# A separate scale and separate memory for the first head pair's weights, and heads in contiguous rows, in a fused attention kernel

### Which function is being tuned?

```python
x = L0_attn_x                                   # 1 x 2048 x 128, float32
xn = _layernorm(x, axis=-1)
x = x + attention0(xn) + ffn0(xn)
xn = _layernorm(x, axis=-1)
x = x + attention1(xn) + ffn1(xn)

def attention0(x):                              # 16 heads of 64, causal
    q = einsum('bsd,qd->bsq', x, wq)            # heads out of 1024 rows of wq
    kv_latent = einsum('bsd,ld->bsl', x, w_kv_down)
    k, v = kv_latent @ w_k_up.T, kv_latent @ w_v_up.T
    q, k = (a * cos + _rotate_half(a) * sin for a in (q, k))
    probs = softmax(q @ k.T / sqrt(64) + causal)
    return (probs @ v) @ wo.T
```

### What does the change do?

The weights of the first pair (192 of 1,536 columns) are loaded first, get a scale of their own, and WQ gets memory of its own instead of lying in PR. The other seven pairs' weights are loaded after the rotary tables; their maxima, scales and splits are taken between the rope works, with ScalarE in place of GpSimd for the scaling. The host reorders the weight rows so that a head's 64 rows lie side by side, so each copy out of SG is one DMA where there were two. The first row of maxima (`mrow`) is sent ahead of the second head's copies, the first scores are put after pieces 12, 16 and 20 instead of 21, 22 and 23, and `latent_to_model` goes from the pieces of maxima into the rope works. The transposed copy XNT by ScalarE goes away; VectorE reads PSUM instead.

```diff
-SCORES_AFTER = AHEAD * PER_SLOT - 5
+SCORES_AFTER = (12, 16, 20)
-MODEL_AFTER = (2, 5)
+MODEL_AFTER = (13, 15)
+REST_MAX_AFTER, REST_TURN_AFTER, REST_SPREAD_AFTER = (3, 5), 6, 7
+        WQ = sb("WQ", [P, WCOLS])
-        WQ = RAW[:, 0:WCOLS]
-        WKU = RAW[:, WCOLS:2 * WCOLS]
+        WKU = RAW[:, PBUF * 2 * CH - WCOLS:]
...
# SyncE
-            sp.dma_start(WQ[:, :], wqT).then_inc(w_in[0], 16)
+            sp.dma_start(first_block(WQ), first_block(wqT)).then_inc(w_in[0], 16)
             for half in range(2):
-                sp.dma_start(WKU[half * L:half * L + L, :], wkT).then_inc(w_in[1], 16)
+                sp.dma_start(first_block(WKU)[half * L:half * L + L, :], first_block(wkT)).then_inc(w_in[0], 16)
             for half in range(2):
...
+            sp.dma_start(WQ[:, WB:], wqT[:, WB:]).then_inc(w_in[1], 16)
+            for half in range(2):
+                sp.dma_start(WKU[half * L:half * L + L, WB:], wkT[:, WB:]).then_inc(w_in[2], 16)
...
             sp.wait_ge(high_ready, NCH)
+            sp.dma_start(QS[0:HD, 0, :], SG[0:HD, 0, :]).then_inc(first_stack, 16)
             sp.wait_ge(low_ready, NCH)
-            for at, of in STACKS[0]:
-                for low in range(2):
-                    sp.dma_start(QS[HD * low + at:HD * low + at + HD // 2, 0, :], SG[of:of + HD // 2, low, :])\
-                        .then_inc(first_stack, 16)
-            for at, of in STACKS[0]:
-                sp.dma_start(QM[at:at + HD // 2, 0, :], SG[of:of + HD // 2, 0, :]).then_inc(first_low, 16)
-            sp.wait_ge(high_ready, NCH + 2)
-            first_keys(0, first_stack)
+            sp.dma_start(QS[HD:P, 0, :], SG[0:HD, 1, :]).then_inc(first_stack, 16)
+            for c in range(2):
+                sp.wait_ge(high_ready, NCH + c + 1)
+                first_keys(slice(c * CH, (c + 1) * CH), first_quarter[c])
+            sp.dma_start(QM[0:HD, 0, :], SG[0:HD, 0, :]).then_inc(first_low, 16)
             sp.wait_ge(high_ready, 2 * NCH)
-            first_keys(1, second_half)
+            first_keys(slice(2 * CH, S), second_half)
+            mrow(0, 0)
             sp.wait_ge(low_ready, 2 * NCH)
-            for at, of in STACKS[0]:
-                sp.dma_start(KL[at:at + HD // 2, 0, :], SG[of:of + HD // 2, 3, :]).then_inc(first_low, 16)
+            sp.dma_start(KL[0:HD, 0, :], SG[0:HD, 3, :]).then_inc(first_low, 16)
             stack(0, 1, 0)
+            mrow(0, 1)
             stack(0, 1, 1)
-            mrow(0, 0)
-            mrow(0, 1)
             mrow(0, 2)
...
# VectorE: maxima of the first pair alone; the rest after rope works 3 and 5
+            v.wait_ge(w_in[0], 48)
+            v.tensor_reduce(AM[:, 0:1], first_block(WQ), AX.X, ALU.max, apply_absolute_value=True)
+            v.tensor_reduce(AM[:, 2:3], first_block(WKU), AX.X, ALU.max, apply_absolute_value=True).then_inc(am_ready, 1)
-            v.wait_ge(w_in[0], 16)
-            v.tensor_reduce(AM[:, 0:1], WQ[:, :], AX.X, ALU.max, apply_absolute_value=True)
-            v.wait_ge(w_in[1], 32)
-            v.tensor_reduce(AM[:, 2:3], WKU[:, :], AX.X, ALU.max, apply_absolute_value=True).then_inc(am_ready, 1)
+            def rest_max(k):
+                v.wait_ge(w_in[k + 1], 16 + 16 * k)
+                last = v.tensor_reduce(AM[:, 6 + k:7 + k], (WQ, WKU)[k][:, WB:], AX.X, ALU.max, apply_absolute_value=True)
...
# ScalarE: the rest of the weights, between the third and the fourth high part of the queries
+            def rest_weights():
+                act.wait_ge(iv_ready, 2)
+                for k, raw, hi in ((1, WKU, WKH), (0, WQ, WQH)):
+                    for s in range(2):
+                        last = act.activation(rounded_rows(hi, 1, PAIRS, s), raw_rows(raw, 1, PAIRS, s), ACT.Copy,
+                                              scale=IV[:, 6 + k:7 + k])
+                    last.then_inc(w_rounded, 1)
+                for n, (k, raw) in enumerate(((1, WKU), (0, WQ))):
+                    act.wait_ge(w_rounded, n + 1)
+                    act.activation(raw[:, WB:], raw[:, WB:], ACT.Copy, scale=IV[:, 6 + k:7 + k]).then_inc(w_high, 1)
...
+                if k == NCH - 1:
+                    rest_weights()
                 high(*divmod(k, NCH), k, 0, RB0)
...
# GpSimd
-                pool.tensor_scalar(raw[:, WB:WCOLS], raw[:, WB:WCOLS], IV[:, 2 * k:2 * k + 1], None, ALU.mult)\
-                    .then_inc(w_scaled, 1)
-                pool.tensor_tensor(lo[:, WB:WCOLS], raw[:, WB:WCOLS], hi[:, WB:WCOLS], ALU.subtract).then_inc(w_low, 1)
+            for k in range(ROPES):
+                low(*divmod(k, NCH), k, 0, RB0)
+                if k == NCH - 1:
+                    rest_low(1, 1)
+                if k == NCH:
+                    rest_low(0, 2)
```

More of the change, by code:

```diff
@@ L41 @@
 WCOLS = PAIRS * WB
-STACKS = tuple(tuple((j * (HD // 2), (2 * j + slot) * (HD // 2)) for j in range(2)) for slot in range(2))
 PBUF = 4
@@ L175, in build @@
         SIN = sb("SIN", [P, S])
[L177 to L180, removed]
+        WQ = sb("WQ", [P, WCOLS])
+        WQH = sb("WQH", [P, PAIRS * 2 * P], F16)
+        WQL = sb("WQL", [P, PAIRS * 2 * P], F16)
+        WKH = sb("WKH", [P, PAIRS * 2 * P], F16)
+        WKL = sb("WKL", [P, PAIRS * 2 * P], F16)
         GGH = sb("GGH", [P, PAIRS * D], F16)
@@ L206, in build @@
         RD2 = sb("RD2", [P, NT])
-        AM = sb("AM", [P, 6])
-        AMX = sb("AMX", [P, 3])
+        AM = sb("AM", [P, 8])
+        AMX = sb("AMX", [P, 4])
         GM = sb("GM", [P, 2])
         ZM = sb("ZM", [P, NCH])
[L211 to L214, removed]
+        DG = sb("DG", [3, 4, 3])
+        AMG = sb("AMG", [P, 8])
+        EX = sb("EX", [P, 8])
+        IV = sb("IV", [P, 8])
         ONES = sb("ONES", [P, P])
@@ L220, in build @@
         SC = sb("SC", [P, 8])
+        SX = sb("SX", [P, 4])
         TC = sb("TC", [P, 16])
@@ L262, in build @@
         (C_B1, C_B2, C_B3, C_B4, G_B1, G_B2, G_B3, AR, SIGN, GAMMA, BETA) = range(11)
-        x_in, w_in = [sem(f"x_in{c}") for c in range(NCH)], [sem("wq_in"), sem("wk_in")]
+        x_in, w_in = [sem(f"x_in{c}") for c in range(NCH)], [sem("first_w_in"), sem("wq_in"), sem("wk_in")]
         m_in, rest_in = sem("m_in"), sem("rest_in")
@@ L316, in build, with raw_rows, rounded_rows @@
         block = ctx.enter_context(nc.Block())
+        def raw_rows(w, a, b, swapped):
+            return w[:, a * WB:b * WB].rearrange("p (r h c) -> p r h c", h=2, c=WB // 2)\
+                [:, :, :, swapped * (HD // 2):swapped * (HD // 2) + HD]
+        def rounded_rows(w, a, b, swapped):
+            return w[:, a * 2 * P:b * 2 * P].rearrange("p (r s h c) -> p r s h c", s=2, h=2, c=HD)[:, :, swapped, :, :]
         def first_block(w):
@@ L350, in bank_read @@
             if kind == "peak":
-                return dg_ready, a + 2
+                return dg_ready, a + 3
             if kind == "spread":
@@ L386, in stack @@
                     sp.wait_ge(scores_ready, 2 * ((pair_ - 1) * SLOTS + (slot + 1) * UNITS))
-                for at, of in STACKS[slot]:
-                    sp.dma_start(QS[at:at + HD // 2, slot, cs], SG[of:of + HD // 2, 0, cs]).then_inc(stacked[slot][half], 16)
-                    for low in range(2):
-                        sp.dma_start(KK[HD * low + at:HD * low + at + HD // 2, slot, cs], SG[of:of + HD // 2, 2, cs])\
-                            .then_inc(stacked[slot][half], 16)
-                sp.wait_ge(low_ready, n)
[L393 to L398, removed]
+                rows_ = slice(HD * slot, HD * slot + HD)
+                sp.dma_start(QS[0:HD, slot, cs], SG[rows_, 0, cs]).then_inc(stacked[slot][half], 16)
+                for low in range(2):
+                    sp.dma_start(KK[HD * low:HD * low + HD, slot, cs], SG[rows_, 2, cs]).then_inc(stacked[slot][half], 16)
+                sp.wait_ge(low_ready, n)
+                sp.dma_start(QS[HD:P, slot, cs], SG[rows_, 1, cs]).then_inc(stacked[slot][half], 16)
+                sp.dma_start(QM[0:HD, slot, cs], SG[rows_, 0, cs]).then_inc(stacked_low[slot][half], 16)
+                sp.dma_start(KL[0:HD, slot, cs], SG[rows_, 3, cs]).then_inc(stacked_low[slot][half], 16)
             def mrow(e, c):
@@ L403, in mrow, with first_keys @@
                 sp.dma_start(QM[HD:HD + 1, e % 2, c * CH:(c + 1) * CH], MT[:, c % 2, :]).then_inc(mrow_stacked[c % 2], 16)
-            def first_keys(half, ready):
-                cs = slice(half * 2 * CH, (half + 1) * 2 * CH)
-                for at, of in STACKS[0]:
-                    for low in range(2):
-                        sp.dma_start(KK[HD * low + at:HD * low + at + HD // 2, 0, cs], SG[of:of + HD // 2, 2, cs])\
-                            .then_inc(ready, 16)
+            def first_keys(cs, ready):
+                for low in range(2):
+                    sp.dma_start(KK[HD * low:HD * low + HD, 0, cs], SG[0:HD, 2, cs]).then_inc(ready, 16)
             sp.wait_ge(high_ready, NCH)
+            sp.dma_start(QS[0:HD, 0, :], SG[0:HD, 0, :]).then_inc(first_stack, 16)
```

(173 more changed lines are left out.)

20 lines of the change are left out of this document (7 added, 13 removed).

### What does the profiler show before the change?

One profiled execution on the slowest core, in us unless ns is written; L12 is line 12 of the kernel. 1 busy time (PEld: TensorE's weight loads), 2 busy tenths in 40 slices (PEclk: granted clock), 3 DMA queues, 4 the chain that ended last, 5 costly groups with the idle time before them and its releaser, 6 DMA issues.

```text
span 807.9 us, 24693 instructions
## 1 busy us (share of the span) xinstructions
PE 761.1 (94%) x9959; PEld 503.2 (62%) x9959; DVE 660.5 (82%) x1609; ACT 492.4 (61%) x855; POOL 651.4 (81%) x713
## 2 busy tenths in 40 slices
PE   2767999999999999999999999999999999999887
PEld 1323666766676666766676667666666667676534
DVE  6876898888989899888888897889888987774684
ACT  6733666566656667565656665666656566666554
POOL 1735999889988989899978999898989999999200
PEclk9967999999999999999999999999999999999999
DMA  8341011110012011201111001301120112100224
GB/s 260 96 106 27 3 42 41 38 44 25 19 47 75 2 41 42 67 16 42 34 42 47 22 22 46 76 3 41 41 72 12 41 35 58 32 3 2 54 52 105
DMA packets 28354, 37.72 MB, mean 47 GB/s; under 512 B 8400, under 2 KB 13648, under 8 KB 28240
## 3 DMA queue, kind: packets, MB, share of 16 engines
q1 hardware_dynamic: 28240, 36.14, 17.6%
HBM read 6.69 MB, written 1.05 MB: 10 GB/s over the span
## 4 chain that ended last, share of the span: by engine, by line
PE 67%; DVE 19%; issue 5%; ACT 4%; SPq 3%; DMA 2%; ACTq 0%; DVEq 0%
PE ST L598 12%; PE ST L599 11%; PE WK L576 11%; PE OO L618 6%; PE OO L616 6%; PE OO L620 6%; DVE MP L1060 5%; DVE WK L1109 2%; DVE XN L1112 2%; DVE WK L1056 2%; DMA PR<-wkT 2%; DVE XN L1117 1%; PE ST L602 1%; PE WK L628 1%; PE WK L564 1%
## 5 line engine op out<-in xcount | busy, mean ns | idle before, releaser
L1516 POOL TENSOR_TENSOR PL<-PR 128x512 f16<-128x512 f32 (+3 forms) x640 | 565.8, 916 | 78.2 <-ACT PR L1349 75.0
L1349 ACT ACTIVATE PR<-ST,SC 128x512 f32<-128x512 f32 (+3 forms) x640 | 378.9, 621 | 208.3 <-PE ST L599 125.2
L1060 DVE TENSOR_REDUCE MP<-WK 128x1 f32<-128x512 f32 x384 | 260.0, 685 | 69.8 <-PE WK L576 68.1
L616 PE MATMUL OO<-LS,PR 128*128 128x65 f16 x2176 | 230.7, 192 | 0.5 <-POOL PL L1516 0.2
L618 PE MATMUL OO<-LS,PR 128*128 128x64 f16 x2176 | 230.3, 193 | 0.0
L620 PE MATMUL OO<-LS,PL 128*128 128x65 f16 x2176 | 229.7, 192 | 0.0
L598 PE MATMUL ST<-QS,KK 128*128 128x512 f16 (+3 forms) x640 | 222.9, 348 | 7.1 <-DMA QM<-MT 4.9
L576 PE MATMUL WK<-KK,QS 128*128 128x512 f16 (+3 forms) x640 | 223.8, 353 | 4.6 <-DMA KK<-SG 3.9
L599 PE MATMUL ST<-QM,KL 65*128 65x512 f16 (+3 forms) x640 | 224.2, 350 | 0.0
L616 PEld LDWEIGHTS OO<-LS,PR 128*128 128x128 bf16 x2176 | 201.7, 97 | 27.9 <-POOL PL L1516 0.9
L618 PEld LDWEIGHTS OO<-LS,PR 128*128 128x128 bf16 x2176 | 200.1, 97 | 23.1
(11 more groups left out here) (250 smaller groups left out, 833.8 us busy)
## 6 DMA issues: line engine op xcount, KB each, us to landing
KK<-SG SPq DMA_DIRECT2D x128, 64.0 KB, 2.0
QS<-SG SPq DMA_DIRECT2D x120, 64.0 KB, 2.0
QM<-SG SPq DMA_DIRECT2D x60, 64.0 KB, 2.0
KL<-SG SPq DMA_DIRECT2D x60, 64.0 KB, 2.0
SG<-COS SPq DMA_DIRECT2D x16, 128.0 KB, 2.3
X<-x SPq DMA_DIRECT2D x4, 256.0 KB, 3.7
COS<-cosT SPq DMA_DIRECT2D x2, 512.0 KB, 10.7
SIN<-sinT SPq DMA_DIRECT2D x2, 512.0 KB, 16.6
```

The lines of the kernel that those rows point to most:

```text
L616: pe.matmul(o, PH[:, b, j, ts], LS[:, k0 + j, 0:L + 1], start=(k0 + j + t == 0), stop=False, skip_group_check=True)
L1060: v.tensor_reduce(best, WK[:, bank_of(n), 0:w], AX.X, ALU.max).then_inc(piece_done, 1)
L1349: act.activation(PR[:, g % PBUF, j, n0:CH], ST[:, scores_bank(g, j), n0:CH], ACT.Exp, scale=SC[:, 0:1]).then_inc(probs_ready, 1)
L1516: pool.tensor_tensor(PL[:, b, j, n0:CH], PR[:, b, j, n0:CH], PH[:, b, j, n0:CH], ALU.subtract)\
```

### How long did it take before?

| what | value |
|---|---|
| median of 3 runs | 809.5 us (809.05 to 810.01) |
| the profiled execution's own time | 809.71 us |
| span of its records | 807.9 us |
| busy share PE, DVE, ACT, POOL | 94%, 82%, 61%, 81% |
| PE busy in 0:10, 10:20, 20:30, 30:40 us | 1.27, 3.54, 8.01, 7.51 us |
| PE busy in 40:50, 50:60, 60:70, 70:80 us | 5.13, 7.92, 5.09, 9.66 us |
| granted PE clock (share of full) in the same last four | 0.85, 0.50, 0.50, 0.96 |
| PE busy in 80:90 us | 10.00 us |

### What was predicted before the run?

The prologue ahead of slot 0 was taken as the bound, with TensorE full behind it. Gains of 6.2 us idle time and about 2 us moved matmuls, less up to 3, gave about -5 us: 804.3 us, range 800 to 808.3.

### Did it help?

Change in run time: -0.33%.

| | before | changed |
|---|---|---|
| median | 809.2 us (807.38 to 810.33, 20 runs) | 806.6 us (803.31 to 808.29, 20 runs) |
| ratio, 95% interval | | 0.9967 [0.9959, 0.9976] |
| profiled execution: its own time, span | 809.71, 807.9 us | 805.81, 804.0 us |

The change makes the kernel faster by 0.33%, 2.7 us by the ratio.

A forecast was written before the change was run, and what follows sets the result against it.

The forecast's parts named there:

- the steady part behind slot 0: Behind slot 0: TensorE is full, 10.00 us busy in 80:90, and only the number of DMAs for later pairs changes.
- the first rope starts at 16.5 us: Front of the prologue: maxima no longer wait for DMA, so the first rope starts 6 us earlier than 22.58.
- given back to the other pairs' weights: Middle of the prologue: VectorE's maxima and scales and ScalarE's six passes, about 6.7 us, keep the first maximum at 46 to 48.
- the queue holds the score: End of the prologue: row issued at 64.42 behind 24 copies, first score at 66.23, VectorE idle 6.22 us; the change removes this.
- near 58 was said: End of the prologue: the first scores then wait for KL, near 58 us.
- its pieces do not quite run through as was said: End of the prologue: VectorE's 26 pieces of maxima were to run through, without the 6.22 us of idle time.
- slot 0 comes 5 us earlier: End of the prologue: slot 0 starts near 66 instead of 71.3 us; the sum is about -5 us.
- The term of about 2 us for the moved matmuls: Ahead of slot 0: moved matmuls gain about 2 us, beside 6.2 us of idle time gained.
- The way to a slower kernel: Prologue: ScalarE's passes and GpSimd's late subtractions hold the last key parts until 60 us and more; 812 us; slower 0.07.

### Why was the prediction right in its mechanism, and twice as large as the gain?

Main cause: the maxima's first row no longer waits in SyncE's queue behind the second head's copies. With two row transfers moved ahead of them, and nothing else, the kernel before takes 805.31 us, a ratio of 0.9955 [0.9938, 0.9971]; the whole change has 0.9967 [0.9959, 0.9976]. With the rows put back, the changed kernel takes 812.38 us, 6.3 us more (differences to the changed kernel go by the ratios to the kernel before, which was timed anew beside these runs). All else in the change adds up to nothing that these intervals can tell, because its parts work against each other: the early loads of the first pair's weights are worth 4.0 us, and the place given to the work on the other pairs' weights costs 6.3. Half as many copies and the earlier places of the first scores were not taken alone.

Point by point:

- That nothing changes in the steady part behind slot 0: right. The changed kernel is 4.92 us ahead at the 4th row of maxima and 4.94 us ahead at the 64th.
- That the first rope starts at 16.5 us by loading 192 columns first: right, 15.98. With all weights loaded first and awaited again it starts at 20.78 and the changed kernel takes 4.0 us more (810.66 us), so this stage does earn its time.
- That most of it is given back to the other pairs' weights, with the first maximum at 46 to 48 us: right, 47.85. With ScalarE's passes and GpSimd's subtractions for them moved behind the first pair's parts, the first maximum starts at 42.08 and the kernel takes 799.77 us, 6.3 us less. Moving GpSimd's part alone gave 805.33 us, 1.5 us less with overlapping intervals, so ScalarE's passes, alone or together with GpSimd's, are what gives it back.
- That at the end the queue holds the score, by about 0.63 us for each copy: right. In the kernel before, 24 copies were issued from 49.20 to 64.42 us, 0.63 us each, and the row, ready at 49.42, stood behind them. In the changed kernel the first score starts at 57.51 (near 58 was said), and VectorE's idle time went from 6.22 to 1.88 us, so that its pieces do not quite run through as was said. The Trainium skill, in "DMA: Bandwidth & Descriptors", section "Anatomy of one DMA — SWDGE (gpsimd) path", says that "any semaphore wait happens on the issuing sequencer before dispatch"; the trace agrees for SyncE: with GpSimd's two subtractions moved behind, the copy into KL had its data at 51.95 us and was issued at 54.41, behind a row whose wait for VectorE ended at 53.61.
- That slot 0 comes 5 us earlier and so the kernel is 5 us faster: the failed step is the size of this sum. It was taken from one trace of the kernel before, and that one was late: in a second trace of the same kernel wkT landed 2.4 us earlier (its maximum ran at 14.63 instead of 17.07 us; with the row alone moved, behind the same loads, at 15.41) and the last row of maxima came at 730.80 instead of 733.03. Against the changed kernel's 728.09 this leaves 2.7 us, against the first trace 4.9. And a term was missing: the part behind the last row takes 75.91 us in the one trace of the changed kernel and 74.87 and 74.90 in the two traces before, 1.0 us back. There a stretch of TensorE at 1.2 GHz lies on float32 matmuls that the chain goes through (four of them take 1.98 us instead of 1.08). So the spans differ by 3.9 us from the first trace and by 1.7 from the second; the 2.7 us of the 20 runs each lie between. Why that stretch falls later in the changed kernel was not tried, and whether this part is longer in most of its executions stays open. The term of about 2 us for the moved matmuls no run took alone.
- The way to a slower kernel (key parts held until 60 us): it did not come. KL is issued at 54.23, and the first score waits 0.26 us for it.

### What carries over to other kernels?

In a queue that issues in program order, put the small transfer that the next stage waits for ahead of the bulk that is needed later; here that alone was worth as much as the whole change. But whatever stands behind it then waits until it is ready, as the copy into KL did for 2.5 us in one trace. Work that is deferred to let a first stage start early has to go behind everything that this stage hands on, or it costs what the early start brought: with the same passes on ScalarE and GpSimd the kernel takes 806.6 or 799.77 us, by their place. Take the start of a prologue from more than one trace, as loads land differently from one execution to the next.

### What did the runs show of the hardware?

The landing of the weights differs by 2.4 us between two executions of the same program, and all behind it shifts with it: 2.23 us at the 4th row of maxima as at the 64th. SyncE issues a copy about every 0.63 us (24 of them from 49.20 to 64.42 us in the kernel before), and a wait in its queue holds the copies behind it (the copy into KL for 2.5 us, with GpSimd's subtractions moved). Over the 20 runs of the changed kernel the time goes with the mean granted clock of TensorE: 803.31 us at 0.987, 808.29 us at 0.976. At a granted clock of 0.50, a matmul of 512 float16 columns starts 0.43 us after the one before it (the ropes from 29.87 us on in the changed kernel), at 1.00 it is 0.22 us (those from 20.72 on); the Trainium skill, in "TensorE: Matmul & The Clock Gate", section "Wait — 56ns, not 53.3ns?", gives 426.7 and 215.7 ns, which agrees. The first ropes (15.98 to 20.20 us) also start 0.43 us apart, although the profile gives a granted clock of 1.00 for 16:20; why stays open.
